# Cross attention's start and end, the first expert gate and the values of linear attention rearranged in a fused float32 perceiver kernel

## The diff under test

Five parts.

1. The constants' block and the latents' norm are taken into `cross_attention_0`. The order of weights is now keys 0, values 0, keys 1, values 1, queries 0, queries 1. The context goes first; the latents are normalised beside it, turned behind the first keys (`turn_latents`) and scaled by ACT. The queries of each half are computed in units 0 and 1, between values and scores, from the unsplit float32 weights and latents: one float32 product in place of three passes.
2. `project_out` of cross attention is taken in as well. The tiles of `Wo` are split in unit 31 into the buffers that held the keys' weights; batch 0 is projected ahead of the last outputs, batch 1 at the end. `sums` runs by group.
3. The gate is taken into the experts' block: PE goes from the logits to the first tile; the transposes of the gates follow the second tile, the products with the second bias the fourth. DVE's steps for the two batches stand side by side with one wait.
4. `Silu` replaces `Sigmoid` and the product by `glu`; the added 1 moves into the bias and the bounds of the clip.
5. `v` of linear attention has no zero blocks; each token place and batch is a 64x64 product of its own, on one of four tiles of PE, and two units are done as a pair.

The diff, cut:

```diff
-X0_WQ, X0_WK, X0_WV, X0_WO = 0, 2, 4, 6
+X0_K, X0_V, X0_Q, X0_WO = (0, 2), (1, 3), (4, 5), 6
...
-def constants(c, n0_col, n0_cols):
...
+                sp.dma_start(c.x[:], c.dram["x"].rearrange("b p d -> p b d")).then_inc(c.x_loaded, 16)
                 load(0)
...
+                c.load_weight(sp, X0_K[0])
+                c.load_weight(sp, X0_V[0])
...
                 sp.dma_start(cos[:], c.dram["cos"]).then_inc(tables, 16)
                 sp.dma_start(sin[:], c.dram["sin"]).then_inc(tables, 16)
+                c.load_weight(sp, X0_K[1])
                 load(1)
...
+                lat_root_of(0)
                 root_of(0)
-                root_of(1)
+                c.split_hi(act, X0_K[0], to=wk_hi[:, 0])
+                lat_root_of(1)
                 for half in range(2):
                     context_out(0, half)
...
+                c.split_hi(act, X0_V[0], to=c.w_hi[:, 0])
+                act.wait_ge(lat_ready, 32)
+                for k in range(KC):
+                    act.wait_ge(xt_turned, 1)
+                    act.activation(xt[:, k, :], c.psum[:, BS + 2 + k // 2, T * (k % 2):T * (k % 2) + T], ACT.Identity,
+                                   scale=lat[:, 0, k:k + 1], bias=lat[:, 1, k:k + 1]).then_inc(xt_ready, 1)
+                root_of(1)
+                c.split_hi(act, X0_K[1], to=wk_hi[:, 1])
+                c.split_hi(act, X0_V[1], to=c.w_hi[:, 1])
...
                     for j in range(NT):
+                        if m == UNITS - 1:
+                            act.wait_ge(k_ready, TG * UNITS)
+                            c.split_hi(act, X0_WO + j, to=wk_hi[:, j])
                         values(m, j)
...
+                def queries(half):
+
+                    t = X0_Q[half]
...
+                    for i in range(4):
+                        w = slice(i * P, (i + 1) * P)
+                        for k in range(KC):
+                            mm = pe.matmul(c.psum[:, BS + i, 0:T], c.raw[:, t % RAW, k, w], xt[:, k, :], start=k == 0, stop=k == KC - 1)
+                        mm.then_inc(q_ready, 1)
...
+                def sums(b, g):
+
+                    pe.wait_ge(added, 2 * (PER * (b + 1) - G + g + 1))
...
+                def project(b):
+
+                    tokens = slice(b * P, (b + 1) * P)
+                    if b == 0:
+                        pe.wait_ge(c.lo_ready, X0_WO + 2)
+                        pe.wait_ge(v_out, NT * UNITS)
+                    for t in range(2):
+                        pe.wait_ge(lo_ready, G * b + t + 1)
...
+                    if m == 0:
+                        turn_latents()
...
+                    if m < 2:
+                        queries(m)
                     scores(m)
+                sums(1, 0)
+                project(0)
                 outputs(UNITS - 1)
-                sums(1)
-
-        project_out(c, "x0", ot_hi, ot_lo, X0_WO, 2)
+                sums(1, 1)
+                project(1)
...
-                    act.activation(sig[:, q], glu[:, q], ACT.Sigmoid, scale=ALPHA).then_inc(sig_ready, 1)
+                    act.activation(sig[:, q], glu[:, q], ACT.Silu, scale=ALPHA).then_inc(sig_ready, 1)
...
-                    dve.tensor_tensor(gated[:, q], glu[:, q], sig[:, q], ALU.mult).then_inc(gated_ready, 1)
-                    dve.wait_ge(lin_ok, s + 1)
-                    dve.wait_ge(gated_ready, s + 1)
-                    dve.scalar_tensor_tensor(h[:, q], lin[:, q], 1.0, gated[:, q], ALU.add, ALU.mult).then_inc(h_ready, 1)
+                    dve.scalar_tensor_tensor(h[:, q], sig[:, q], 1.0 / ALPHA, lin[:, q], ALU.mult, ALU.mult).then_inc(h_ready, 1)
...
+                    if isinstance(e, int) and s == 1:
+                        pe.wait_ge(g_ready, 1)
+                        for b in range(B):
+                            x = pe.transpose(c.psum[0:E, BG + 1, b * P:(b + 1) * P], gates[:, b, :], c.ident[:])
+                        x.then_inc(gt_ready, 1)
+                    if isinstance(e, int) and s == 3:
+                        pe.wait_ge(gt_out, 1)
+                        for b in range(B):
+                            mm = pe.matmul(c.psum[:, BG + b, :], gt[:, b * P:(b + 1) * P], given.b2[:], start=True, stop=True)
+                        mm.then_inc(gy_ready, 1)
...
-        v = sb("v", [P, P, P])
+        v = sb("v", [P, P, HD])
...
-                    pool.memset(v[half_of(b), :, (1 - b) * HD:(2 - b) * HD], 0.0).then_inc(zeroed, 1)
...
+        def out_bank(pair, b):
+            return BO + 2 * (pair % 2) + b
...
-                for u in range(UNITS):
-                    pe.wait_ge(divided, u + 1)
-                    if u >= 4:
-                        pe.wait_ge((o_act, o_dve)[u % 2], u // 2 - 1)
+                for pair in range(UNITS // 2):
+                    pe.wait_ge(divided, 2 * pair + 2)
+                    if pair >= 2:
+                        pe.wait_ge(o_act, pair - 1)
+                        pe.wait_ge(o_dve, pair - 1)
                     for x in range(TU):
-                        t = TU * u + x
-                        mm = pe.matmul(c.psum[:, BO + u % 4, HD * x:HD * x + HD], v[:, t, :], q[:, t, :], start=True, stop=True)
+                        for b, half in ((0, 0), (1, 1), (0, 1), (1, 0)):
+                            t = TU * (2 * pair + half) + x
+                            mm = pe.matmul(c.psum[half_of(half), out_bank(pair, b), HD * x:HD * x + HD],
+                                           v[half_of(b), t, :], q[half_of(b), t, :], start=True, stop=True)
                     mm.then_inc(o_ready, 1)
```

More of the change, by code:

```diff
@@ L509, in _ @@
                     load(n)
-                for t in range(X0_WK + RAW, X0_WO + RAW):
+                for t in range(X0_WO, X0_WO + RAW):
                     c.load_weight(sp, t)
@@ L513, in _ @@
                     load(n)
+                for t in range(X0_WO + RAW, X0_WO + RAW + 2):
+                    c.load_weight(sp, t)
             @block.gpsimd
             def _(pool):
+                c.pool_chain.step(pool.memset(c.ident[:], 0.0))
+                pool.affine_select(out=c.ident[:], in_=c.ident[:], compare_op=ALU.not_equal, fill=1.0, base=0,
+                                   pattern=[[-1, P]], channel_multiplier=1).then_inc(consts, 1)
                 pool.memset(ones[:], 1.0).then_inc(consts, 1)
@@ L668, in low, with lat_spread @@
                                       ot_hi[:, 4 * g:4 * g + 4, b * P:(b + 1) * P].bitcast(F32), ALU.subtract).then_inc(lo_ready, 1)
-                for t in range(2):
-                    c.split_lo(dve, X0_WQ + t)
+                own = c.dve_chain
+                def lat_spread(rnd, src):
+                    for b in range(B):
+                        own.done(dve.bn_stats(lat_stats[:, b, :], src[:, b, :]))
+                    own.wait()
+                    for b in range(B):
+                        own.done(dve.bn_aggr(lat_mv[:, b, :], lat_stats[:, b, :]))
+                    own.wait()
+                    dve.sem_inc(lat_var, 1)
@@ new lines, in lat_norm, with queries @@
+                def lat_norm(rnd, src, dst):
+                    dve.wait_ge(lat_rooted, rnd + 1)
+                    own.step(dve.reciprocal(lat_rstd[:], lat_root[:]))
+                    for b in range(B):
+                        dve.tensor_scalar(dst[:, b, :], src[:, b, :], lat_mv[:, b, 0:1], lat_rstd[:, b:b + 1],
+                                          ALU.subtract, ALU.mult).then_inc(lat_normed, 1)
+                    dve.wait_ge(lat_normed, B * (rnd + 1))
+                def queries(half):
+                    for i in range(2):
+                        p = 4 * half + 2 * i + 1
+                        dve.wait_ge(q_ready, p + 1)
+                        dve.tensor_copy(q[:, p // 2, 1, :], c.psum[:, BS + p % 4, 0:T]).then_inc(q_swapped_out, 1)
+                    dve.sem_inc(c.lo_ready, 1)
@@ L837, in _ @@
-                for p in range(8):
-                    queries(p)
-                pe.wait_ge(q_out, 4)
-                pe.wait_ge(q_swapped_out, 4)
+                def sums(b, g):
+                    pe.wait_ge(added, 2 * (PER * (b + 1) - G + g + 1))
+                    if (b, g) == (B - 1, 0):
+                        pe.wait_ge(v_out, NT * UNITS)
+                    elif b == B - 1:
+                        pe.wait_ge(p_ready, HG * UNITS)
+                    for t in range(TG):
+                        for i in range(2):
+                            cols = slice((2 * t + i) * P, (2 * t + i + 1) * P)
+                            for x in range(2):
+                                mm = pe.matmul(c.psum[DH * x:DH * x + DH, sums_bank(b, g), cols], ones[:], acc[:, g, 2 * i + x, t, :],
+                                               start=t == i == 0, stop=True, skip_group_check=True)
+                    mm.then_inc(d_ready, 1)
@@ L850, in _ @@
                         if m == PER:
-                            sums(0)
+                            for g in range(G):
+                                sums(0, g)
```

(15 more changed lines are left out.)

327 lines of the change are left out of this document (151 added, 176 removed).

## What the kernel has to compute

```python
q = ln(latents) @ Wq;  k, v = split(ln(context) @ Wkv)
q, k = apply_rope(q, cos, sin), apply_rope(k, cos, sin)
x = x + softmax(q @ k.T * 64 ** -0.5) @ v @ Wo + bo
```

```python
x_glu = jnp.minimum(h[..., ::2], LIMIT)
x_lin = jnp.clip(h[..., 1::2], -LIMIT, LIMIT)
h = x_glu * jax.nn.sigmoid(ALPHA * x_glu) * (x_lin + 1.0)
acc = acc + we[:, None] * (h @ w2 + b2)
```

## Where the time went without the edit

| what | us |
|---|---|
| median of 3 runs | 2021.77 (2020.98 to 2023.73) |
| profiled execution | 2018.46 |
| its span, first to last instruction | 2016.8 |
| PE busy | 1825.7 |
| DVE busy | 1307.1 |
| ACT busy | 906.8 |
| POOL busy | 182.2 |

### Profiler output for the unedited kernel

The page is one execution under the profiler, slowest core; times in us unless marked ns, Lnnn a source line. Parts: engine busy times, 40 slices in busy tenths (PEclk is TensorE's granted clock), DMA queues, the critical chain, the costliest instruction groups (busy, mean ns, idle before and its releaser), DMA issues. The chain is left out here.

```text
span 2016.8 us, 37272 instructions
## 1 busy us (share of the span) xinstructions
PE 1825.7 (91%) x15780; PEld 1608.9 (80%) x15780; DVE 1307.1 (65%) x1637; ACT 906.8 (45%) x1340; POOL 182.2 (9%) x100
## 2 busy tenths in 40 slices
PE   4999999999956895999997998999699989799997
PEld 4888888888845774999996887887599987677786
DVE  5666667666556755887874435544659555588885
ACT  3433343443235432655553226324523444388774
POOL 0233222222301000000000000000020000000011
PEclk8999999999977996999997999999899999699999
DMA  5200000000013341555453110100055313378874
GB/s 214 95 22 23 12 22 12 23 12 12 2 47 125 123 149 67 187 183 193 172 201 123 42 32 3 43 22 2 22 175 178 134 64 105 125 280 298 300 282 166
DMA packets 38658, 216.28 MB, mean 107 GB/s; under 512 B 5344, under 2 KB 5600, under 8 KB 14832
## 3 DMA queue, kind: packets, MB, share of 16 engines
q1 hardware_dynamic: 37360, 205.76, 29.1%
q0 software_dynamic: 1152, 8.39, 1.1%
HBM read 213.61 MB, written 0.52 MB: 106 GB/s over the span
## 5 line engine op out<-in xcount | busy, mean ns | idle before, releaser
L149 DVE TENSOR_TENSOR w_lo<-raw,w_hi 128x2048 fp32r<-128x2048 f32 x116 | 264.6, 2291 | 94.0 <-ACT w_hi L141 90.5
L141 ACT CAST w_hi<-raw 128x2048 fp32r<-128x2048 f32 x114 | 216.2, 1909 | 215.4 <-PE psum L164 122.8
L162 PE MATMUL psum<-xt_hi,w_hi 128*128 128x256 f32 x848 | 247.8, 292 | 21.6 <-DVE w_lo L149 9.3
L163 PE MATMUL psum<-xt_lo,w_hi 128*128 128x256 f32 x848 | 244.8, 289 | 0.0
L164 PE MATMUL psum<-xt_hi,w_lo 128*128 128x256 f32 x848 | 244.5, 288 | 0.0
L162 PEld LDWEIGHTS psum<-xt_hi,w_hi 128*128 128x128 f32 x848 | 167.9, 198 | 25.5 <-issue 11.9
L163 PEld LDWEIGHTS psum<-xt_lo,w_hi 128*128 128x128 f32 x848 | 167.9, 198 | 0.3
L164 PEld LDWEIGHTS psum<-xt_hi,w_lo 128*128 128x128 f32 x848 | 167.6, 198 | 0.0
L1655 DVE TENSOR_REDUCE at_mx<-psum 128x2 f32<-128x512 f32 x128 | 79.6, 686 | 135.4 <-PE psum L1755 135.4
L162 PE MATMUL psum<-x_ct_hi,x_wk_hi 128*128 128x256 f32 x512 | 148.4, 290 | 4.2 <-DVE x_ct_lo L629 4.2
L163 PE MATMUL psum<-x_ct_lo,x_wk_hi 128*128 128x256 f32 x512 | 144.8, 283 | 0.0
(11 more groups left out here) (345 smaller groups left out, 4564.4 us busy)
## 6 DMA issues: line engine op xcount, KB each, us to landing
raw<-in_weights SPq DMA_DIRECT2D x174, 1024.0 KB, 4.9
x_raw<-in_ctx SPq DMA_DIRECT2D x32, 512.0 KB, 3.6
a_bv<-in_a_bv SPq DMA_DIRECT2D x1, 2048.0 KB, 7.2
x_cos<-in_cos SPq DMA_DIRECT2D x1, 1024.0 KB, 5.5
x_sin<-in_sin SPq DMA_DIRECT2D x1, 1024.0 KB, 7.6
residual<-in_x SPq DMA_DIRECT2D x1, 512.0 KB, 3.6
x_bias<-in_x_bo SPq DMA_DIRECT2D x2, 256.0 KB, 7.4
a_bias<-in_a_bo SPq DMA_DIRECT2D x2, 256.0 KB, 6.5
```

Source lines behind the costliest of these rows:

```text
L141: act.copy(to, self.raw[:, first % RAW]).then_inc(self.hi_ready, 1)
L149: dve.tensor_tensor(to, self.raw[:, first % RAW], hi.bitcast(F32), ALU.subtract)\
L162: pe.matmul(out, lhs[0], rhs[0], start=first, stop=False)
L163: pe.matmul(out, lhs[0], rhs[1], start=False, stop=False)
```

## Expected

PE was busy 91% of the span, so gains lay where it stands still or works below its pace. Terms of 2.0 + 1.1 + 8.5 + 9.5 + 0 + 13.4 = 34.5 us gave 1987 us, range 1979 to 2001.

## Measured

The kernel now needs 1.9% less time.

The changed kernel takes **1983.74 us** (median of four runs, 1982.68 to 1986.13) against 2022.0 us (2020.98 to 2023.73) for the kernel before on the same chip: ratio 0.9814, 95% interval 0.9802 to 0.9826. The forecast was 1987 us, between 1979 and 2001. The profiled execution took 1983.56 us, its span 1981.9 against 2016.8.

The account below looks back on a forecast made before the run.

Parts of the forecast that it names:

- Start: Start of cross attention: first keys 24 us earlier, most given back by the scores of unit 1; gain 2.0 us.
- The idle time of 5 us: Start of cross attention: PE idles about 5 us, as ACT has latents before the root, DVE the norm before rotations.
- 2 us for the clock: Start of cross attention: about 2 us lost to the clock, which fell in an idle time of that length.
- Unit 16: Middle of cross attention: sums of group 0 no longer wait for the last addition; gain 1.1 us.
- End: End of cross attention: batch 0's output projection runs in PE's idle time, batch 1's at the end; gain 8.5 us.
- Gate: Gate and experts: first expert product follows the logits at once, small gate products join the full stream; gain 9.5 us.
- Silu: Experts: takes 22 us of work from DVE, but beside a busy PE; gain 0.
- Values: Linear attention: 64x64 products on four tiles at 27 ns a record, 1.9 us a pair with copies; gain 13.4 us.
- A: Values of linear attention: tiles sharing rows wait for each other, 55 ns a record; 2000 us in total; chance 0.15.
- B: Queries in units 0 and 1: float32 costs twice, 0.85 us a product; 2001 us in total; chance 0.05.
- C: Values of linear attention: four tiles don't run side by side, 111 ns a record; 2029 us in total; chance 0.03.
- D: Start of cross attention: ACT's or DVE's queue later than laid out, costing 5 us; 1994 us in total; chance 0.12.

Follow-up runs that it names:

- root_first: The changed kernel with ACT's root of context chunk 1 and two weight splits moved ahead of the latents' four activations; 1976.49 us (ratio 0.9774).
- sigmoid: The changed kernel with Sigmoid, the product by glu and the added 1 as before, in the merged gate and experts; 1983.26 us (ratio 0.9811).
- rows_in_turn: The changed kernel with a pair's value products ordered by batch, two tiles of the same rows in turn; 1983.16 us (ratio 0.9811).

## Review

### Why the prediction held, and where it missed

- **Start.** The first keys were forecast at 20.1 us and came at 21.39, as ACT saw the tables at 16.3 and not at 15.2: from the earlier trace rows I had read when the bytes had moved, and took that for the time at which the wait ends. The idle time of 5 us that I named was 4.77, and a half of the queries took 7.07 us instead of 6.8. What I priced at 2 us for the clock `root_first` shows at 2.1.
- **Unit 16.** DVE's wait of 1.20 us is gone. The divisions there start 1.3 us earlier, beyond the gain of the start; at unit 31 0.9 us of it are left, where 1.1 was forecast.
- **End.** The norm was forecast at 584 and started at 583.86. That it fits to 0.1 us is partly luck, as the parts of that sum were less exact: the start and unit 16 brought 0.7 us less, and the end 1.2 more. I kept the 1.63 us of a block's boundary; with the projection in the same block it is 0.67, and that is most of it. In self attention's own boundary 0.92 became 0.58, part of the 0.8 that I had at zero.
- **Gate.** The mechanism was right in every row: no wait of PE from the logits on. The first expert product starts at 774.38 instead of 798.86, 24.5 us earlier, where the norm ahead of it was 12.87 earlier: 11.6 us for the 11.5 of the forecast. The first `lin` is 11.1 us ahead in the same way, as the first tile runs at a lower granted clock (0.70 over its first 10 us, 0.76 before). The transposes take 0.1 us of the stream and the products with the bias 1.9 (800.14 to 802.04), the 2.0 of the forecast. By the next norm 10.0 us are left for the forecast's 9.5; what made up the difference in the later experts stays open.
- **Silu.** Nothing, as forecast and as `sigmoid` shows.
- **Values: the step that failed.** "I take 27 ns" from the loads of two row halves failed: in a burst it is 14.8, with all four tiles side by side. Over the whole stage the records do come at (1632.5 - 1618.8)/511 = 26.8 ns, but it is waits that make them so, and that this fits 27 is luck. The stage came out near the forecast, 16.5 us for 17.1, because DVE's copies hold it at 1.77 us a pair, as said (1.9 with handovers in the forecast), and because PE's stops about every 128 records, most likely the supply of instructions, which no rival of mine had, keep it at 25 ns a record in the long run. With half of the copies gone the stage still took 13.8 us. So there were two limits close to each other, and I knew of one.
- **The total.** 34.5 us was forecast and 34.9 came by the spans, and that this is so close is partly luck. The profiled execution of before was 3.5 us quicker than the median of its runs, 1 to 2 us of them in its last stretch and the rest not placed. Against the medians the gain was 38.3 us, 3.8 more than the forecast, and these are the 3 us and more by which 1983.74 lies below 1987. Without the last stretch the parts bring 37.3 by the same two spans: the terms of the end, the gate and the values, and self attention, which stood at nothing, were somewhat low, and the two at the start and unit 16 somewhat high.
- **Rivals.** A is refuted by `rows_in_turn`, and by the 14.8 ns where it needed 55. B had 0.85 us for a float32 query product, where 7.07/16 = 0.44 was measured. C needed 99 ns a record. D's late queues were there (6.46 us of DVE's wait), but inside the forecast's own account.

### What to carry to other kernels

When a stage is taken into another block so that its wait is hidden, write down the order of each queue again: three calls in a wrong place on ACT cost 7 us here, more than the whole gain at the start, and over a quarter of it was clock. The many small products of this kernel were held by three things in turn: the tiles' own pace, the copies behind them and, most likely, the supply of instructions; halving one showed the next. A gain of 2 or 3 us read between two rows is safe only when the stretch behind it has kept its clock.
